# Four pairs of expert weights requested during the last tiles of the row-product experts

**Profiler page.** The page is one execution under the profiler, slowest core; times in us unless marked ns, Lnnn a source line. Parts: engine busy times, 40 slices in busy tenths (PEclk is TensorE's granted clock), DMA queues, the critical chain, the costliest instruction groups (busy, mean ns, idle before and its releaser), DMA issues. The chain is left out here.

```text
span 824.2 us, 12010 instructions
## 1 busy us (share of the span) xinstructions
PE 699.0 (85%) x3216; PEld 516.0 (63%) x3217; DVE 479.2 (58%) x1141; ACT 340.3 (41%) x492; POOL 437.4 (53%) x576
## 2 busy tenths in 40 slices
PE   5999999897849999999429999999999989998430
PEld 4778778686638888888328666666666666664110
DVE  5455444565625666666667777676766766653025
ACT  4223242234413333333405666565555555553005
POOL 1020323225312555555644778887888877885226
PEclk9999999999959999999759999999999999999656
DMA  9940400304164333433469999999999999996675
GB/s 357 382 187 0 154 1 27 127 20 185 70 247 143 127 104 133 131 133 107 159 218 371 328 309 300 306 311 300 323 326 323 324 309 315 319 299 131 177 217 216
DMA packets 60945, 175.42 MB, mean 213 GB/s; under 512 B 9326, under 2 KB 9582, under 8 KB 59376
## 3 DMA queue, kind: packets, MB, share of 16 engines
q1 hardware_dynamic: 42256, 126.04, 42.6%
q0 software_dynamic: 18656, 48.97, 22.8%
HBM read 130.80 MB, written 45.86 MB: 214 GB/s over the span
## 5 line engine op out<-in xcount | busy, mean ns | idle before, releaser
L560 PE MATMUL pb<-parts 128*128 128x512 f32 x576 | 140.1, 400 | 13.6 <-ACT parts L1260 10.2
L1509 POOL DMA_INDIRECT y_d<-obuf,idx x64 | 107.7, 1683 | 63.5 <-issue 27.4
L560 PEld LDWEIGHTS pb<-parts 128*128 128x128 f32 x576 | 109.3, 192 | 37.3 <-ACT parts L1260 9.8
L685 PE MATMUL pb<-parts,z_hi 128*128 x456 | 113.6, 405 | 3.8 <-issue 2.4
L685 PEld LDWEIGHTS pb<-parts,z_hi 128*128 128x128 f32 x456 | 86.2, 192 | 25.2 <-issue 6.4
L1350 ACT ACTIVATE obuf<-pb,wgt 128x512 f32<-128x512 f32 x64 | 44.1, 688 | 135.8 <-DMA y_d<-obuf,idx 108.0
L1481 POOL DMA_INDIRECT gateT<-x_d,idx x48 | 63.5, 1323 | 33.5 <-issue 24.0
L801 PE MATMUL pb<-wrest,hT 64*128 64x512 f32 x128 | 71.8, 641 | 0.0
L798 PE MATMUL pb<-raw,hT 128*128 128x512 f32 x128 | 70.3, 631 | 0.7 <-ACT hT L1337 0.7
L775 PE MATMUL pb<-parts,x_r 128*128 128x384 f32 x256 | 56.0, 341 | 0.0
L1050 DVE TENSOR_TENSOR parts<-raw,z_hi 128x1536 f32 (+1 forms) x16 | 28.1, 1758 | 40.2 <-ACT z_hi L1321 40.2
(11 more groups left out here) (176 smaller groups left out, 1405.9 us busy)
## 6 DMA issues: line engine op xcount, KB each, us to landing
raw<-wffn_h SPq DMA_DIRECT2D x64, 768.0 KB, 7.4
raw<-wffn_h SPq DMA_DIRECT2D x32, 512.0 KB, 7.1
raw<-blocks_h SPq DMA_DIRECT2D x8, 1024.0 KB, 6.6
wrest<-wffn_h SPq DMA_DIRECT2D x32, 256.0 KB, 7.4
raw<-y_d SPq DMA_DIRECT2D x16, 512.0 KB, 5.9
xs_d<-z_raw SPq DMA_DIRECT2D x1, 4902.0 KB, 29.0
ubuf<-xs_d SPq DMA_DIRECT2D x19, 258.0 KB, 2.7
yT<-xs_d SPq DMA_DIRECT2D x19, 256.0 KB, 3.0
```

What stands on the lines that cost most here:

```text
L560: last = nc.tensor.matmul(bank[:, :], w[wp][:, k, m * P:(m + 1) * P], parts[:, bass.ds((b % 2) * BLOCK + xp + k * S, S)], start=(n + k == ...
L685: last = nc.tensor.matmul(bank[:, :], rows[xp][:, k * P:(k + 1) * P], parts[:, bass.ds(e * BLOCK + wp + k * D, D)], start=(n + k == 0), st ...
L1509: O.indirect_dma_start(y_d[y], bass.IndirectOffsetOnAxis(idx4[:, u, s:s + 1], 0), obuf[:, u % 2, s, :], None, bounds_check=T + P - 1, oob_ ...
```

**Timings so far.**

- median of 3 runs: 826.48 us (822.16 to 827.74)
- profiled execution: 825.96 us, span 824.2 us
- granted TensorE clock, mean: 0.938
- busy: TensorE, VectorE, ScalarE, GpSimd: 699.0, 479.2, 340.3, 437.4 us
- DMA: 175.42 MB, mean 213 GB/s
- first request of pair 2, 3, 4, 5 in the trace: 395.9, 411.5, 433.7, 435.9 us

**Reference program.**

```python
def reference(x, ids, ctx, Wq, Wv, Wg, Wo, beta, ln_g, ln_b, gate_w, wg, wu, wd):   # x: 4 x 512 x 512
    x = layernorm(x + attn(x))            # linear recurrence over S, gates, output projection
    x = layernorm(x + xattn(x, ids))      # 4 experts, chosen by token id; weights are ctx[e], 512 x 512
    x = layernorm(x + moe(x))
    return x

def xattn(h, ids):                        # "row-product experts"
    e = minimum(clip(ids) // 6250, 3)
    return where(e == k, (silu(h @ ctx[k].T) * (h @ ctx[k].T)) @ ctx[k].T)   # for each k of 4

def moe(x):                               # E = 64 experts, top 8, capacity 128, inner width 192
    w, sel = top_k(softmax(x @ gate_w.T), 8); w = w / sum(w)
    # each expert takes its first 128 tokens
    h = silu(inp @ wg) * (inp @ wu)
    y = scatter_add(w * (h @ wd))
    return y
```

**Modification.** The pieces of pairs 2 to 5 are requested during tiles 16 to 18 and just behind them, each pair when the tile has ended after which the row-product expert in its place isn't read any more. Within a pair each piece waits until the one in front has landed; the residual rows of tile 18 are requested among the pieces of pair 2. The read of `wt` stands ahead of the down weights of pair 5. From the seventh pair on the requests are as before.

```diff
--- before.py
+++ after.py
@@ -50,7 +50,7 @@
 BK_V, BK_Q, BK_G, BK_O, NB = 2, 3, 4, 5, 6
 WRING = 2 * WUP + 2 * D
 RAW = max(RING * WRING, NB * BLOCK)
-assert S == D and XE == 4 and XE * BLOCK <= (RING - 2) * WRING
+assert S == D and XE == 4 and XE * BLOCK <= (RING - 2) * WRING and BLOCK == WRING and NS == NT + XE - 1 and RING == XE + 2
 NEG = -3.0e38
 
 
@@ -457,23 +457,43 @@
                 load_residual(2 * i, 0)
                 load_rows(2 * i + 2, 0)
                 load_residual(2 * i + 1, 1)
+            def up_landed(q, s):
+                sp.wait_ge(wgu_l[q % U][s], 16 * (q // U + 1))
+
+            def down_landed(q):
+                sp.wait_ge(wd_l[q % U], 16 * (q // U + 1))
+                sp.wait_ge(wr_l[q % U], 16 * (q // U + 1))
+
+
+
+            sp.wait_ge(dn_done, NT)
+            load_up(2, 2, 0)
+            up_landed(2, 0)
+            load_up(2, 2, 1)
             load_residual(NS - 1, 0)
-
-            sp.wait_ge(dn_done, NS)
-            load_pair(2)
-
-            for par_ in range(2):
-                sp.wait_ge(scat2[par_], 16 * tiles2[par_])
-            sp.dma_start(wt[:, :, :], x2_d[0:T, D:D + E].rearrange("(t p) e -> p t e", p=P)).then_inc(wt_l, 16)
-            load_pair(3)
-            sp.wait_ge(tok_made, U)
-            for q in range(U, RING):
-                for s in range(2):
-                    sp.wait_ge(wgu_l[q % U][s], 16)
-                sp.wait_ge(wd_l[q % U], 16)
-                sp.wait_ge(wr_l[q % U], 16)
-                load_pair(q)
-
+            up_landed(2, 1)
+            load_down(2, 2)
+            load_rest(2, 2)
+            down_landed(2)
+            for e in range(1, XE):
+                q = e + 2
+                sp.wait_ge(dn_done, NT + e)
+                if q >= U:
+                    up_landed(q - U, 0)
+                    up_landed(q - U, 1)
+                    down_landed(q - U)
+                load_up(q, q % U, 0)
+                up_landed(q, 0)
+                load_up(q, q % U, 1)
+                up_landed(q, 1)
+                if q == RING - 1:
+                    for par_ in range(2):
+                        sp.wait_ge(scat2[par_], 16 * tiles2[par_])
+                    sp.dma_start(wt[:, :, :], x2_d[0:T, D:D + E].rearrange("(t p) e -> p t e", p=P)).then_inc(wt_l, 16)
+                load_down(q, q % U)
+                load_rest(q, q % U)
+                if q < RING - 1:
+                    down_landed(q)
 
 
             def landed(sems_of, q_behind, u, turn):
```

**Forecast.** The prediction took a full DMA to hold the stage of the 32 pairs. Gains of 2 us at the end, 2 us at the first gathers and 1 us on the routing read made 5 to 6 us less: 821 us, range 811 to 828.

**After the run.** New time over old: 1.0233, so slower.

| | before | after |
|---|---|---|
| median | 824.32 us (821.65 to 827.74, 4 runs) | 842.89 us (834.80 to 846.12, 4 runs) |
| ratio | | 1.0233, interval 1.0187 to 1.0279 |
| profiled execution, span | 825.96, 824.2 us | 845.44, 843.6 us |

The account below looks back on a forecast made before the run.

Parts of the forecast that it names:

- free room: Before the stage of the pairs: DMA share 0.39 at 380 to 400 and 420 to 430 us, taking pairs 2 to 5.
- landing with less beside it: Routing read before the stage of the pairs: VectorE waits 2.0 us for it; less traffic beside it gains 1 us.
- counted nothing lost in the tiles of the row-product experts: Row-product stage: no loss from the moved pieces, as TensorE holds its tiles, 17.26 of 20 us busy.
- The way to a slower kernel that the prediction named: Last three tiles: loads and scatters slowed 2 us each, stage 6 us later, 832 us; slower by over 1% given 0.05.
- pairs that run at the faster pace at the end: End of the pairs' stage: about two more pairs run at 9.5 instead of 10.4 us, 2 us gained.
- less traffic at the start: Start of the pairs' stage: fewer bytes beside the first gathers and additions, 2 us gained.
- The lead of two pairs: Weights of the pairs' stage: two pairs fewer to bring once lists are made, loading ending about 23 us earlier at most.
- the load on the DMA slows the pairs: Stage of the 32 pairs: held by a full DMA, 10.4 us a pair at share 0.98 and 1.02.
- the 9.5 us that the prediction read: Pairs' stage at 480 to 500 us: TensorE's time a pair, from 45 matmuls a pair and 95 in 20 us.
- the lead would mostly be given back: Pairs' stage: no engine waits on weights and the DMA stays full, so the lead goes mostly unused; sum 5 to 6 us.

**Why the prediction was wrong.**

**Main cause.** The read of the routing results (`wt`) was held on SyncE. SyncE issues in program order and, in the changed kernel, waits for each piece of pairs 2 to 5 to land before it goes on. A pair takes 14 to 16 us in that way and the four pairs last from 376 to 435 us, but the three tiles over which they were spread take some 8 us each. So SyncE was behind when the last scatter landed, and requested the read 17.4 us after that scatter was issued, 2.8 before. Lists, gathers and all 32 pairs hang on it; the profile shows 10 us in which no engine computes at all, and VectorE waiting 15.4 us for the read. With the read issued by ScalarE and every piece left in place the changed kernel fell from 842.9 to 827.4 us, 0.33% above the kernel before (0.01 to 0.66%). The reverse test agrees: with the pieces of two pairs requested one by one ahead of the read in the kernel before, the read came 13.1 us later, the first gather 11.9 us later, and the kernel took 832.8 us for 823.2. That is 0.8 us for each us at the first gather, so of the 18.6 us lost the 14.6 us by which the read was held explain some 12, as an estimate. Most of the rest fits a slower end of the tiles, taken up below.

**The step that failed.** The prediction put the moved pieces down as DMA load in free room and took the read as landing with less beside it, 1 us gained. It did land quicker, in 3.7 for 5.0 us. But the prediction never asked when the read would be requested, and it let all four pairs go into the free room while the last three tiles run; measured, pair 3 was requested from 391.6 us on, pair 4 from 407.3 and pair 5 from 421.1. The diff shows the read standing behind the wait for pair 5's second piece, so behind eleven landings, three a pair and two of pair 5. The profile before gives the pace: the median piece of 768 KB landed in 7.4 us, and the quickest of the pieces that went into `raw` between 380 and 540 us in 4.5 us:

```profile
DMA to landing us min/median/max: 4.5/7.6/17.6
```

Eleven landings at 4.5 us are 50 us, so from 376 us on the read can't go out before some 426 us (an estimate; it was 429.7), and not at 411. That sum could have been made ahead.

The Trainium skill says the same of the mechanism: "DMA: Bandwidth & Descriptors", section "Anatomy of one DMA — SWDGE (gpsimd) path", has it that a DMA engine doesn't wait on semaphores; any wait happens on the issuing sequencer before dispatch. The traces agree: at 420 to 430 us, within the hold, the DMA was busy for 0.56 of its time, and SyncE waited 3.9 us for a piece right before it requested the read.

A second step failed beside it: the prediction counted nothing lost in the tiles of the row-product experts, as TensorE holds them (17.26 of 20 us busy at 380 to 400 us). In the profile after TensorE was busy for 12.64 of these 20 us, and the last scatter came 7.5 us later.

**The range's other side.** The way to a slower kernel that the prediction named, 832 us by 2 us lost in each of three tiles, was not the main one. The profile after does show a loss there, 7.5 us up to the last scatter, most of it in one wait of ScalarE of 8.9 us (2.5 at most before) for an addition scatter issued 0.14 us ahead of a piece. But with the same requests during the tiles and only the read moved, another profile had 2.8 us there, and moving the pieces behind the last tile as well gave 2.5 us and 826.8 for 827.4 us. Five profiles of kernels in which the requests during the tiles are as before, the kernel before among them, have 33.9 to 34.4 us in that stretch, a spread of 0.5 us; one of them also loads its pieces one by one behind the last tile and has 34.2. So pieces beside these scatters can cost a few us; how much on average is left open. The four runs of the changed kernel lie 11.3 us apart (834.8 to 846.1), those of the kernel before 6.1; the profiled one took 845.4.

**The gain that didn't come.** The prediction counted 2 us for pairs that run at the faster pace at the end and 2 us for less traffic at the start. The stage of the pairs, from first gather to last product, took 336.2 us after for 334.9 before, and 333.0 and 332.4 us in the two kernels with the early pieces and the read on ScalarE. But the kernel before with only the read on ScalarE, and no lead at all, took 331.0. The lead of two pairs shows in no comparison; an effect of 2 us or so can't be told by single profiles. The fairest comparison of times has the read on ScalarE on both sides: 1.0063 of the kernel before without early pieces (1.0020 to 1.0106), 1.0033 with them (1.0001 to 1.0066). That leaves room for the gain that was forecast and for none.

**What held of it.** That the load on the DMA slows the pairs is right: with 672 of 2304 KB a pair left out for pairs 6 to 31, and with them 5823 of 60945 packets, the kernel took 805.7 us for 823.2. TensorE was busy for all of 560 to 600 us, and ScalarE's wait for the additions fell from 98.9 to 4.9 us. The pairs took 9.9 us each for 10.5 before; the 9.5 us that the prediction read from 95 matmul records in 20 us was a little too quick. The kernel's 17.5 us for 17.9 MB are some 1 us a MB; when the same pieces were cut to 64 columns with all packets kept, 18.7 MB less gave 5.9 us, some 0.3 us a MB. Two pairs are 4.7 MB, so by these rates an estimate of 1 to 5 us was all that there was to win, near to what the prediction allowed and at most a quarter of what was lost. Its reading that the lead would mostly be given back fits this, though no run isolates it; it weighed the benefit with care and the order of requests not at all.

**What to carry to other kernels.**

When loads are moved ahead of other requests in an in-order queue, write down when each later request will be issued, not only what the DMA has room for: a wait between pieces turns free bandwidth into a serial chain (here 14 to 16 us a pair) that everything behind it pays. A small read on which the next stage depends belongs ahead of bulk pieces. Check the chain's length against the stretch that is to hide it: the pieces ahead of the read took 54 us and the three tiles some 25.

**What the runs showed of the hardware.**

The same 512 KB read of `wt` landed in 3.7 us with only the down weights of pair 5 behind it in its own queue, in 3.8 us with nothing behind it, in 5.0 us ahead of pair 3 in one queue, in 7.5 and 7.2 us when ScalarE issued it while SyncE requested pieces one by one, and in 11.5 us when ScalarE issued it in the same moment in which SyncE issued pair 3's pieces. So another issuing engine frees the request from program order, but doesn't make it land first; by itself it made the kernel before 0.63% slower (0.20 to 1.06%). The Trainium skill, "DMA: Bandwidth & Descriptors", section "Queues, rings and completion order", states that each DMA engine goes round its queues packet by packet. The read's rows are 256 bytes and those of the gate and up pieces 6 KB, which could leave it a small share and would fit the 11.5 us; no run here separates the packets' size from other causes.

A DMA share near 1 didn't tell whether the DMA set the pace: at 560 to 600 us it was 1.02 in the kernel before, where TensorE idled 1.6 us and ScalarE waited for additions, and 0.99 with the down weights of pairs 6 to 31 loaded for 16 of 128 partitions, where TensorE was busy all the time. Whether bytes or packets count isn't settled: cut to 64 columns, with all 60945 packets kept, these weights' saving was 1.4% (0.6 to 2.3%); cut to 16 partitions, with nearly the same bytes left out (704 and 672 KB a pair), it was 2.3% (1.7 to 2.9%), and the intervals overlap.
